# An LSTM step's cell state: half 0 moved from SBUF to a PSUM bank, and f*c made one operation per half

**Trace summary.** The page is one execution under the profiler, slowest core; times in us unless marked ns, Lnnn a source line. Parts: engine busy times, 40 slices in busy tenths (PEclk is TensorE's granted clock), DMA queues, the critical chain, the costliest instruction groups (busy, mean ns, idle before and its releaser), DMA issues.

```text
span 499.3 us, 31104 instructions
## 1 busy us (share of the span) xinstructions
PE 474.2 (95%) x13134; PEld 427.6 (86%) x13145; DVE 352.2 (71%) x2481; ACT 267.6 (54%) x1869; POOL 7.3 (1%) x19
## 2 busy tenths in 40 slices
PE   8999999999999999999999999999999999999886
PEld 5888988889888898988889898898988889888774
DVE  6577677676677767677776777767677776777775
ACT  3556555555645655555555554555555565555553
POOL 5000000000000000000000000000000000000000
PEclk9899999999999999999999999999999999999999
DMA  6000000000000000010000000000000000000000
GB/s 222 14 4 3 5 26 3 5 26 3 26 4 14 15 5 24 4 26 3 5 26 5 24 5 17 12 5 26 3 25 5 3 25 5 13 5 14 3 5 24
DMA packets 5660, 8.57 MB, mean 17 GB/s; under 512 B 624, under 2 KB 5008, under 8 KB 5520
## 3 DMA queue, kind: packets, MB, share of 16 engines
q1 hardware_dynamic: 5360, 6.44, 4.5%
q10 hardware_dynamic: 160, 0.14, 0.1%
HBM read 4.48 MB, written 2.10 MB: 13 GB/s over the span
## 4 chain that ended last, share of the span: by engine, by line
PE 73%; ACT 17%; DVE 7%; issue 3%; DVEq 0%
PE ig_ps L762 34%; PE fo_ps L762 26%; ACT scan_in L312 6%; DVE H_hi L458 6%; ACT so L316 6%; PE fo_ps L681 5%; ACT tc L320 4%; PE side_ps L696 3%; PE ig_ps L681 2%; PE side_ps L700 1%; PE side_ps L661 1%; PE side_ps L851 1%; DVE chunk_max L404 0%; PE ig_ps L690 0%; PE ig_ps L844 0%
## 5 line engine op out<-in xcount | busy, mean ns | idle before, releaser
L762 PE MATMUL ig_ps<-H_hi,wh_lo 128*128 128x32 f16 x2550 | 243.5, 176 | 0.0
L762 PE MATMUL ig_ps<-H_hi,wh_hi 128*128 128x32 f16 x2550 | 243.3, 176 | 0.0
L762 PE MATMUL fo_ps<-H_hi,wh_hi 128*128 128x32 f16 x1530 | 180.0, 181 | 18.4 <-DVE H_hi L458 3.8
L762 PE MATMUL ig_ps<-H_lo,wh_hi 128*128 128x32 f16 x2550 | 192.2, 176 | 0.0
L762 PE MATMUL fo_ps<-H_hi,wh_lo 128*128 128x32 f16 x1530 | 173.0, 176 | 0.0
L762 PEld LDWEIGHTS fo_ps<-H_hi,wh_hi 128*128 128x128 f16 x1530 | 115.1, 96 | 61.1 <-DVE H_hi L458 52.5
L762 PEld LDWEIGHTS ig_ps<-H_hi,wh_hi 128*128 128x128 f16 x2550 | 161.6, 96 | 0.0
L762 PEld LDWEIGHTS ig_ps<-H_hi,wh_lo 128*128 128x128 f16 x2550 | 161.6, 96 | 0.0
L308 ACT ACTIVATE forget<-fo_ps 128x16 f32<-128x16 f32 x255 | 47.0, 184 | 189.3 <-PE fo_ps L762 189.3
L762 PE MATMUL fo_ps<-H_lo,wh_hi 128*128 128x32 f16 x1530 | 145.4, 178 | 0.0
L762 PEld LDWEIGHTS ig_ps<-H_lo,wh_hi 128*128 128x128 f16 x2550 | 130.8, 96 | 0.0
(11 more groups left out here) (115 smaller groups left out, 369.0 us busy)
## 6 DMA issues: line engine op xcount, KB each, us to landing
out_dram<-o_sb SPq DMA_DIRECT2D x16, 128.0 KB, 2.3
x_in<-in_x_dram SPq DMA_DIRECT2D x15, 128.0 KB, 2.9
wh_sb<-in_L_cond_Wh_dram SPq DMA_DIRECT2D x2, 512.0 KB, 4.4
wx_sb<-in_L_cond_Wx_dram SPq DMA_DIRECT2D x2, 512.0 KB, 6.7
w_sb<-in_L_cond_weight_dram SPq DMA_DIRECT2D x1, 256.0 KB, 7.3
x_in<-in_x_dram ACTq DMA_DIRECT2D x1, 128.0 KB, 5.2
bias_rows<-in_L_cond_b_dram SPq DMA_DIRECT2D x3, 4.0 KB
cond_sb<-in_cond_dram ACTq DMA_DIRECT2D x1, 8.0 KB
```

Source lines behind the costliest of these rows:

```text
L762: return nc.tensor.matmul(to[:, window, :], w[:, k, cols], part[k][:, s % WIN], start=False, stop=True, skip_group_check=True)
```

**Starting point.**

| what | value |
|---|---|
| time, median of 3 runs | 500.79 us (500.48 to 502.17) |
| the profiled execution's own time, its span | 501.1 us, 499.3 us |
| granted TensorE clock | 0.997 of full speed |
| busy: PE, PEld, DVE, ACT | 474.2, 427.6, 352.2, 267.6 us |
| f\*c (L442), 256 times | 183 ns each |
| scan into the cell (L451), 512 times | 208 ns each |
| tanh of the cell (L320), 510 times | 213 ns each |
| share of the chain that ended last: PE, ACT, DVE | 73%, 17%, 7% |

**Computes.**

```python
a = xw_t + prev_h @ Wh                 # 8 x 1024
i = sigmoid(a[:, :H]); f = sigmoid(a[:, H:2*H])
o = sigmoid(a[:, 2*H:3*H]); g = tanh(a[:, 3*H:])
next_c = f * prev_c + i * g
next_h = o * tanh(next_c)
# then x = x + hs
# and  x = x + ((x * ys) @ W1) * d, with ys = cond/16, d = rsqrt(ys**2 @ W1**2 + 1e-8)
```

**Modification.** The cell of half 0 lies in columns of `spare_ps`, a PSUM bank that holds setup values earlier and then took only the dummy matmuls of `warm_up`; these go to another bank now. The cell of half 1 stays in SBUF, in a tile of its own. f\*c, one operation on both halves before, is one operation per half, each with its own semaphore. In half 1 the scan waits for i and g first and then for f\*c.

```diff
-        cells = [sb(f"cells{q}", [P, KC, SLOTS * N]) for q in range(2)]
+        cells1 = [sb(f"cells1{q}", [P, SLOTS * N]) for q in range(2)]
...
+        cells = [(spare_ps[:, (3 + q) * BT * N // 2:(3 + q) * BT * N // 2 + SLOTS * N], cells1[q][:])
+                 for q in range(2)]
...
-        kept_ready = sem("kept_ready")
+        kept_ready = [sem(f"kept_ready{h}") for h in HALVES]
...
-                    nc.scalar.activation(tc[r][h][:], slot(cells[1 - r][:, h], 2), ACT.Tanh,
+                    nc.scalar.activation(tc[r][h][:], slot(cells[1 - r][h], 2), ACT.Tanh,
                                          scale=0.5).then_inc(tc_ready[h], 1)
...
                 dve.wait_ge(forget_ready, t + 1)
-                nc.vector.tensor_tensor(slot(scan_in[r][:, :, 1], 2), forget[r][:], slot(cells[r][:], 2),
-                                        ALU.mult).then_inc(kept_ready, 1)
+                for h in HALVES:
+                    nc.vector.tensor_tensor(slot(scan_in[r][:, h, 1], 2), forget[r][:, h], slot(cells[r][h], 2),
+                                            ALU.mult).then_inc(kept_ready[h], 1)
...
                 if h == 0:
-                    dve.wait_ge(kept_ready, t + 1)
-                dve.wait_ge(ig_ready[h], t + 1)
-                nc.vector.tensor_tensor_scan(cells[1 - r][:, h], scan_in[r][:, h, 0], scan_in[r][:, h, 1], 0.0,
+                    dve.wait_ge(kept_ready[h], t + 1)
+                    dve.wait_ge(ig_ready[h], t + 1)
+                else:
+                    dve.wait_ge(ig_ready[h], t + 1)
+                    dve.wait_ge(kept_ready[h], t + 1)
+                nc.vector.tensor_tensor_scan(cells[1 - r][h], scan_in[r][:, h, 0], scan_in[r][:, h, 1], 0.0,
                                              ALU.mult, ALU.add).then_inc(c_ready[h], 1)
...
-                    warm_up(1, spare_ps)
+                    warm_up(1, fo_ps[0][:].rearrange("p a t s -> p (a t s)"))
...
-            warm_up(2, spare_ps)
+            warm_up(2, fo_ps[0][:].rearrange("p a t s -> p (a t s)"))
```

More of the change, by code:

```diff
@@ L362, in _ @@
                 act.wait_ge(c_ready[h], 1)
-                nc.scalar.activation(tc[0][h][:], slot(cells[1][:, h], 2), ACT.Tanh, scale=0.5).then_inc(tc_ready[h], 1)
+                nc.scalar.activation(tc[0][h][:], slot(cells[1][h], 2), ACT.Tanh, scale=0.5).then_inc(tc_ready[h], 1)
             rescale(fo_ps[0][:, KC:KC + 1])
@@ L379, in _ @@
             for h in HALVES:
-                nc.vector.memset(cells[0][:, h], 0.0).then_inc(c0_ready, 1)
+                if h == 1:
+                    nc.vector.memset(cells[0][h], 0.0).then_inc(c0_ready, 1)
                 for part in (H_hi, H_lo):
@@ L418, in _ @@
             nc.vector.tensor_scalar(scale_i[:], scale_w[:], 0.5, None, ALU.mult).then_inc(scale_ready, 1)
+            nc.vector.memset(cells[0][0], 0.0).then_inc(c0_ready, 1)
             dve.wait_ge(scale_ready, 1)
@@ L850, in warm_up @@
                 for _ in range(times):
-                    nc.tensor.matmul(bank[:], warm[:, 0:P], warm[:], start=True, stop=True)
+                    nc.tensor.matmul(bank, warm[:, 0:P], warm[:], start=True, stop=True)
             pe.wait_ge(warm_set, 1)
-            warm_up(WARM_UPS[0], side_ps)
+            warm_up(WARM_UPS[0], side_ps[:])
             pe.wait_ge(ident_ready, 1)
@@ L859, in _ @@
             ins.then_inc(condT_ready, 1)
-            warm_up(WARM_UPS[1], side_ps)
+            warm_up(WARM_UPS[1], side_ps[:])
             pe.wait_ge(ys_ready, 1)
```

**Outcome.** About level: a run takes 0.22% more time than it did.

| | before | after |
|---|---|---|
| time, median (22 runs each) | 500.86 us (499.85 to 502.29) | 502.04 us (501.06 to 503.40) |
| span of the profiled execution | 499.3 us | 500.1 us |
| VectorE: share busy, instructions counted on the page | 71%, 2481 | 74%, 2737 |

The ratio is 1.0022, with a 95% interval of 1.0014 to 1.0030: 1.2 us slower. I had forecast 498.3 us, in a range of 494.5 to 503.0.

A forecast was written before the change was run, and what follows sets the result against it. The prediction took the step's loop through half 0, repeated 255 times, as the bound, with half 1 limiting the gain. Of half 0's 50 ns, 10 ns per step gave 2.5 us: 498.3 us, range 494.5 to 503.0.

The forecast's parts named there:

- Half 0 about 50 ns earlier: In the step's loop through half 0, shorter f*c and tanh from PSUM bring half 0 about 50 ns earlier.
- The 10 to 20 ns for the shorter f\*c: VectorE's f*c of half 0 has half the elements, off the second half's back: 10 to 20 ns less.
- the 30 to 40 ns for tanh from PSUM: ScalarE's tanh of cell 0 reads PSUM instead of SBUF: 30 to 40 ns less.
- The scan into PSUM, which I took as unchanged: VectorE's first scan now writes PSUM; no row had that price, so its time was taken as unchanged.
- TensorE runs half 0's products early and then waits for half 1: TensorE, needing half 1 only 0.20 us after half 0, would run half 0's eight products early, then wait.
- Half 1's chain hangs on ScalarE's i and g of half 1: ScalarE's i and g of half 1 end 40 ns before the second scan; nothing in the change shortens that.
- Half 1 arrives with at most 10 or 15 ns to spare: H_hi of half 1 ends about 50 ns before its weight load, as in half 0: 10 or 15 ns spare.
- I count 10 ns gained per step: Of half 0's 50 ns, each time step keeps 10 ns: 2.5 us in all.
- The strongest way to the other side: Scan into PSUM 40 ns longer, second scan queues, both halves some 25 ns later: about 507 us; slower 0.22.
- the second f\*c fits in front of the first scan: On VectorE, the added f*c of half 1 fits before the first scan's operand is ready.

**Why the prediction was wrong.**

I forecast 498.3 us, 2.5 us faster; the change measured 502.04 us against 500.86, 1.2 us slower. The time lies in the range that I gave, 494.5 to 503.0, but on the other side of the time before. The main cause is two things together: the gain in half 0 never reaches the end of a step, and six VectorE instructions come 0.29 to 0.33 us late, which makes six steps 1.57 us longer in all. Each 128 instructions of VectorE's program there is a boundary behind which the next one can be late, and the longer program puts six of them between f\*c and the second scan. With the change in place and unused memsets that move the boundaries elsewhere, no instruction was late and the kernel took 500.62 us, the time of before; with four memsets more, which put a boundary ahead of half 1's scan in each eighth step, it took 509.95 us.

- Half 0 about 50 ns earlier: right. Its H_hi starts 46 ns earlier (875 instead of 921 ns behind forget, the forget gate with which ScalarE opens a step). The 10 to 20 ns for the shorter f\*c were 17, the 30 to 40 ns for tanh from PSUM were 36. The scan into PSUM, which I took as unchanged, is 9 ns longer.
- TensorE runs half 0's products early and then waits for half 1: right. Its loads for the two halves are 0.24 us apart instead of 0.20.
- Half 1's chain hangs on ScalarE's i and g of half 1, which the change does not shorten: right. Half 1's scan starts 32 ns behind their end and 625 ns behind forget, before and after, whether the first scan starts at 434, at 416 or, with both cells in SBUF, at 423 ns.
- "Half 1 arrives with at most 10 or 15 ns to spare", and so "I count 10 ns gained per step": wrong, and the first step that failed. TensorE's load for H_hi of half 1 (the first fp16 part of its new state) comes 4 ns earlier, and the step stays at 1866 ns (1865 after). I had looked at the first wait for half 1 only. A later one, for H_lo of half 1 (the second fp16 part, which VectorE forms last), ended last already before the change: the load for it starts 53 ns behind the end of H_lo, 0.07 us behind the pair ahead of it where back-to-back pairs are 0.05 apart. So half 1 had nothing to spare. With half 1's cell in PSUM instead of half 0's, H_hi of half 1 came 28 ns earlier, the step fell by the same 28 ns to 1838, and the kernel took 495.69 us; with both cells in SBUF half 0 was 34 ns later than with the change, and the step stayed at 1867 ns.
- The strongest way to the other side, a scan into PSUM that is 40 ns longer in every step: not what happened. It is 9 ns longer, and with both cells in SBUF and f\*c in two operations the kernel took 502.6 us, as slow as with the PSUM cell (1.0039 of before, 1.0025 to 1.0053, against 1.0022, 1.0014 to 1.0030).
- What I left out: the added instructions' place in the program. I asked only whether the second f\*c fits in front of the first scan, and it does. But f\*c in two operations adds one operation and one separate wait, two instructions in each step, and that moves every later boundary. In six steps it falls ahead of a scan or ahead of the wait between the scans, which costs 1.57 us. The kernel before took 502.56 us, 2.0 us more, with six memsets near its start that move its boundaries to its scans, so the loss is not the new operations' own time.

That the lateness has to do with the loading of VectorE's code is the likely reading, and is not shown. What speaks for it is the distance of 128 instructions and the row on the page for queue 14, which moves instructions, here of the kernel before and of the kernel after (packets, MB, share):

```profile
q14 instruction: 37, 0.30, 0.2%
```

```profile
q14 instruction: 41, 0.34, 0.2%
```

VectorE's trace has 512 records more after the change, and the queue four packets more. The Trainium skill's page "Vector Engine (DVE) Microarchitecture Reference", section "Instruction fetch and dispatch (NX sequencer)", gives an instruction as exactly 64 bytes. By that, as an estimate, 512 instructions are 32.8 KB and 128 are 8192 bytes; the trace agrees, as each of these packets is 8192 bytes there, and four are 32.8 KB. But by the traces' times no such packet is itself what is waited for: behind each of the 56 scans and waits that came over 0.12 us late, in five kernels, a packet of the queue starts 0.6 to 1.0 us later, and none is under way while the instruction is late. What the instruction waits for stays open.

Which boundaries cost something can be read from all seven traces, though no run was made to test it. Some of VectorE's waits are records of their own (EVENT_SEMAPHORE, 21 ns): mostly one in each step before the change, and two after. An instruction on a boundary directly behind such a wait started 416 to 447 ns behind it, 48 times out of 48. With one instruction between them, 12 started at 450 to 472 ns and two, not late, at 677; with two between, three started at 506 ns and the rest, not late, at 591 or more. Whatever stood further behind, at 582 ns or more, was not late, where other steps give it a usual time. So in the kernel after 18 of its 26 boundaries cost nothing, among them those ahead of f\*c, H_lo and H_hi of half 1. Two delayed half 0 by 44 and 76 ns, which cost their steps 11 ns at most, and six cost their step. The wait that the change adds between the scans makes a boundary on the second scan dearer: in the kernel after it usually starts 127 ns behind that wait and was 289 to 292 ns late; in the kernel before with six memsets more, where it usually starts 296 ns behind the last wait, it was 153 to 155 ns late.

**What to carry to other kernels.**

Where two halves share a loop, find the half whose arrival ends the last wait, through all of its products, before making the other one faster; here the same edit on half 1 gave 1%, and on half 0 nothing. In a long unrolled program with steps under 2 us, a change of 0.2% can be only where code boundaries fall: compare the median step with the sum, look for single late instructions at a fixed distance, and move them with a few harmless instructions before judging an edit. Here the costly places were those where an instruction was due within 0.5 us behind a separate wait.

**What the runs showed of the hardware.**

- At fixed places 128 VectorE instructions apart, an instruction can start 0.15 to 0.33 us late (153 to 155 ns on a second scan of the kernel before, 312 to 331 on its first scan). Three kernels with VectorE's instructions in the same places were late at the same six numbers, and where the place in the step was held it was thirty times out of thirty.
- An instruction at such a place never started less than 416 ns behind VectorE's last separate wait (186 places in seven traces); those that usually start 582 ns or more behind it were not late, where a usual time is known.
- Each packet of instructions on queue 14 was 8192 bytes; one started 0.6 to 1.0 us behind each of the 56 scans and waits that came over 0.12 us late.
- A 128x8 tanh on ScalarE took 177 ns from PSUM and 213 ns from SBUF; a 128x24 scan on VectorE took 216 ns into PSUM and 207 into SBUF.
- A memset of one element on VectorE took 59 ns in its row, and four of them 0.12 us; two to four in the idle time of each step left the step at 1866 ns.
